# Both pairs of a chunk of gate and up units multiplied by quarters, and VectorE's weight sums placed at other points

**Profile.** The page is one execution under the profiler, slowest core; times in us unless marked ns, Lnnn a source line. Parts: engine busy times, 40 slices in busy tenths (PEclk is TensorE's granted clock), DMA queues, the critical chain, the costliest instruction groups (busy, mean ns, idle before and its releaser), DMA issues.

```text
span 4834.7 us, 80934 instructions; the slowest of 8 cores (4812.2 to 4834.7 us)
## 1 busy us (share of the span) xinstructions
PE 4776.9 (99%) x23168; PEld 2257.8 (47%) x23168; DVE 3561.9 (74%) x5625; ACT 2113.6 (44%) x3584; POOL 1616.3 (33%) x1683
## 2 busy tenths in 40 slices
PE   7999999999999999999999999999999999999999
PEld 4444444444444444444444444444444444444444
DVE  4477777777777777777787777777777777777776
ACT  5444444444444444444444444444444444444443
POOL 0133333333333333333333333333333333333332
PEclk9999999999999999999999999999999999999999
DMA  6554654554554554654657544544544544544544
GB/s 141 122 93 79 106 92 78 103 90 84 103 92 81 99 92 81 104 91 77 102 111 138 92 86 86 95 87 82 98 87 78 99 88 77 99 88 77 99 88 100
DMA packets 103289, 455.05 MB, mean 94 GB/s; under 512 B 11616, under 2 KB 11616, under 8 KB 77664
## 3 DMA queue, kind: packets, MB, share of 16 engines
q0 software_dynamic: 94752, 414.75, 50.1%
q1 hardware_dynamic: 8112, 35.13, 2.3%
HBM read 839.91 MB, written 24.64 MB: 179 GB/s over the span
## 4 chain that ended last, share of the span: by engine, by line
PE 97%; DMA 2%; DVE 1%; issue 0%; ACT 0%; POOL 0%; DVEq 0%; ACTq 0%; SPq 0%; POOLq 0%
PE psum L880 90%; PE psum L865 4%; PE psum L794 1%; PE psum L765 1%; DMA gu_sb<-x 1%; DMA gu_sb<-wgu 1%; PE psum L895 0%; PE psum L780 0%; DMA xnT<-s_spill 0%; DVE g_sb L603 0%; DVE tmp L611 0%; PE psum L755 0%; DVE h_sb L668 0%; POOL h_sb L263 0%; DVE wd_sb L555 0%
## 5 line engine op out<-in xcount | busy, mean ns | idle before, releaser
L880 PE MATMUL psum<-xnT,gu_sb 128*128 128x512 f16 x7168 | 1687.2, 380 | 0.0
L880 PE MATMUL psum<-wd_sb,h_sb 128*128 128x512 bf16 x7056 | 1533.2, 379 | 0.0
L880 PE MATMUL psum<-x_sums,gu_sb 128*128 128x512 f16 x6144 | 1455.9, 380 | 16.1 <-DVE tmp L611 16.1
L263 POOL TENSOR_TENSOR h_sb<-tmp 128x512 bf16<-128x512 f32 x512 | 640.0, 1265 | 2129.1 <-ACT tmp L459 1078.7
L611 DVE TENSOR_TENSOR tmp<-tmp,psum 128x512 f32<-128x512 f32 x1528 | 1021.0, 685 | 247.9 <-PE psum L880 235.8
L880 PEld LDWEIGHTS psum<-xnT,gu_sb 128*128 128x128 bf16 x7168 | 702.7, 98 | 808.8 <-issue 7.2
L452 ACT ACTIVATE tmp<-psum 128x512 f32<-128x512 f32 x1528 | 906.4, 599 | 396.6 <-PE psum L880 394.0
L880 PEld LDWEIGHTS psum<-wd_sb,h_sb 128*128 128x128 bf16 x7056 | 690.4, 98 | 832.5
L880 PEld LDWEIGHTS psum<-x_sums,gu_sb 128*128 128x128 bf16 x6144 | 601.3, 98 | 718.3 <-issue 25.4
L285 POOL TENSOR_TENSOR g_sb<-g_sb,tmp 128x512 f32<-128x512 f32 x488 | 604.9, 1269 | 793.6 <-DVE tmp L611 793.6
L421 ACT ACTIVATE psum<-psum 128x512 f32<-128x512 f32 x508 | 289.6, 581 | 760.7 <-PE psum L880 641.9
(11 more groups left out here) (99 smaller groups left out, 2859.4 us busy)
## 6 DMA issues: line engine op xcount, KB each, us to landing
gu_sb<-wgu POOLq DMA_DIRECT2D x192, 1024.0 KB, 9.1
wd_sb<-wd POOLq DMA_DIRECT2D x256, 512.0 KB, 11.4
gu_sb<-wgu POOLq DMA_DIRECT2D x128, 256.0 KB, 4.8
gu_sb<-wgu POOLq DMA_DIRECT2D x64, 512.0 KB, 6.6
gu_sb<-x SPq DMA_DIRECT2D x19, 512.0 KB, 4.8
s_spill<-h_sb SPq DMA_DIRECT2D x16, 512.0 KB, 2.9
xnT<-s_spill SPq DMA_DIRECT2D x16, 512.0 KB, 11.4
out<-x SPq DMA_DIRECT2D x15, 512.0 KB, 5.1
```

The lines of the kernel that those rows point to most:

```text
L263: g.tensor_tensor(m.H(blk, n), m.t(tg), m.t(tu), op=ALU.mult).then_inc(m.s_pl, 1)
L880: inst = p.matmul(out, lhs, rhs, start=(start and kt == 0), stop=(kt == 3), skip_group_check=True)
```

**Starting point.**

| what | value |
|---|---|
| time, median of 3 runs | 4859.22 us (4858.91 to 5426.22) |
| profiled execution: span of the slowest core | 4834.7 us (the cores: 4812.2 to 4834.7) |
| granted TensorE clock, core by core | 0.996 to 0.998 |
| busy: TensorE, VectorE, ScalarE, GpSimd | 99%, 74%, 44%, 33% |
| VectorE add into a copy of a bank, L611 | 685 ns |
| VectorE gu sum, 128x1024 bf16, L543 to L548 | 685 to 693 ns |
| VectorE h sum, 128x512 bf16, L695 | 423 ns |
| GpSimd multiply, 128x512, L263 | 1265 ns |
| TensorE idle for VectorE's L611 | 16.1 us |
| VectorE idle for the gu loads, at L543 | 19.7 us |

**Reference program.**

```python
def expert_step(acc, w):                 # 8 experts; x is [16384, 1024]
    wg, wu, wd = w                       # 1024x4096, 1024x4096, 4096x1024
    h = jax.nn.silu(x @ wg) * (x @ wu)
    return (acc + h @ wd, None)

xn = _layernorm(x, axis=-1)
s = _L0_attn_ref(xn, L0_attn_input_weights, L0_attn_output_weight)
g = _silu(_L0_ffn_ref(xn, L0_ffn_Wg, L0_ffn_Wu, L0_ffn_Wd))
x = x + s * g
```

**Patch.**

`kind` makes group 2 an `E` and group 3 an `O`, so the second pair also shares quarter products. The first-half multiplies of an `O` unit (`h_first`) go from VectorE to GpSimd. The sums of h of a pair stand together at the end of its `O` unit (`h_sums`); the gu sums stand at the heads of the two `D` units and in the second `O` unit; the wd sums stand in the second `O` unit, half at its head and half at its end. TensorE waits for each weight sum at the product that uses it. The loads of odd groups come in two pieces. Semaphores are named accordingly; unchanged lines are cut.

```diff
 def kind(unit):
-    return "D" if unit[0] == "D" else "EONN"[unit[3]]
+    return "D" if unit[0] == "D" else "EO"[unit[3] % 2]
...
+def in_pieces(n):
+
+    return n % 2 == 1 and n > 1
+
+
 def gu_count(n):
 
-    return sum(1 for i in range(n % NGU, n + 1, NGU) if i % GPC != GPC - 1)
+    return sum(1 for i in range(n % NGU, n + 1, NGU) if not in_pieces(i))
...
 
                 g.wait_ge(m.s_pr, pr(k, "v"))
                 g.wait_ge(m.s_cl, 4 * (N_O[k] + 1))
-                load_gu_rest(n - 1 + NGU)
-                if chunk(unit):
+                if n - 1 + NGU < NP * NG:
+                    load_gu_rest(n - 1 + NGU)
+                if chunk(unit) and unit[3] == 1:
                     load_wd(chunk(unit))
-            blocks = ((S3, "c21", 4, 5), (A22, "c22", 2, 3))
-            for blk, name, tg, tu in blocks[::-1] if kind(unit) == "N" else blocks:
+            def h_first(g01):
+                g.wait_ge(m.s_sl, sl(k, ("q0", "q1")[g01]))
+                g.wait_ge(m.s_q, qa(k, ("q21", "q12")[g01]))
+                g.tensor_tensor(m.H(A11, n - 1 + g01), m.q_x(g01, 0), m.q_x(g01, 1), op=ALU.mult).then_inc(m.s_ha, 1)
+
+            if kind(unit) == "O":
+                h_first(0)
+            for blk, name, tg, tu in ((A22, "c22", 2, 3), (S3, "c21", 4, 5)):
                 g.wait_ge(m.s_sl, sl(k, name))
                 g.wait_ge(m.s_c, ca(k, name + "_1"))
                 g.tensor_tensor(m.H(blk, n), m.t(tg), m.t(tu), op=ALU.mult).then_inc(m.s_pl, 1)
-            if kind(unit) == "E":
+            if n + NGU < NP * NG:
                 g.wait_ge(m.s_pr, PR0[k + 1])
-                load_gu_ahead(n + NGU)
-            elif n + NGU < NP * NG:
-                g.wait_ge(m.s_pr, PR0[k + 1])
-                load_gu(n + NGU)
+                if kind(unit) == "E":
+                    load_gu_ahead(n + NGU)
+                else:
+                    load_gu(n + NGU)
+            if kind(unit) == "O":
+                h_first(1)
             for f in SENDS.get(k, ()):
                 send(f)
...
             g01 = unit[3] % 2
             if N_O[k]:
-                a.wait_ge(m.s_ha, N_HA[k])
+                a.wait_ge(m.s_ha, N_HA[k] - 1 + g01)
             else:
...
                     if kind(UNITS[k - 1]) == "D":
                         a.wait_ge(m.s_pl, N_PL[k - 1] + t0 + x - 1)
                     else:
-                        a.wait_ge(m.s_pl, N_PL[k - 1] + (t0 // 2 if kind(UNITS[k - 1]) == "N" else 3 - t0 // 2))
+                        a.wait_ge(m.s_pl, N_PL[k - 1] + t0 // 2)
...
-    def gu_sums(n):
+    def gu_t1(n):
 
         w = lambda r: m.gu_sb[:, n % NGU, 1024 * r:1024 * (r + 1)]
-        if n % GPC == GPC - 1:
-            v.wait_ge(m.s_gx, 48 * (n // GPC + 1))
+        if in_pieces(n):
+            v.wait_ge(m.s_gx[n // 2 % 2], 32 * ((n // 2 + 1) // 2))
         else:
             v.wait_ge(m.s_gu[n % NGU], 16 * gu_count(n))
         v.tensor_tensor(w(T1), w(T3), w(B11), op=ALU.subtract).then_inc(m.s_cg, 1)
+
+    def gu_t3(n):
+
+        w = lambda r: m.gu_sb[:, n % NGU, 1024 * r:1024 * (r + 1)]
         v.wait_ge(m.s_cg, 4 * n + 1)
         v.tensor_tensor(w(T3), w(B22), w(T3), op=ALU.subtract).then_inc(m.s_cg, 1)
...
+    def gu_t2(n):
+
+        w = lambda r: m.gu_sb[:, n % NGU, 1024 * r:1024 * (r + 1)]
+        v.wait_ge(m.s_cg, 4 * n + 1)
         v.tensor_tensor(w(T2), w(B22), w(T1), op=ALU.subtract).then_inc(m.s_cg, 1)
+
+    def gu_t132(n):
+        gu_t1(n)
+        gu_t3(n)
+        gu_t2(n)
+
+    def gu_t4(n):
+
+        w = lambda r: m.gu_sb[:, n % NGU, 1024 * r:1024 * (r + 1)]
+        if in_pieces(n):
+            v.wait_ge(m.s_gr[n // 2 % 2], 16 * ((n // 2 + 1) // 2))
         v.wait_ge(m.s_cg, 4 * n + 3)
         v.tensor_tensor(w(T4), w(B21), w(T2), op=ALU.subtract).then_inc(m.s_cg, 1)
 
...
+    def gu_sums(n):
+        gu_t132(n)
+        gu_t4(n)
+
+    def wd_t1(n):
+        for r in (T3, B11, B22, B21):
+            v.wait_ge(m.s_wd[r], 16 * (n + 1))
+        v.tensor_tensor(m.wd(T1), m.wd(T3), m.wd(B11), op=ALU.subtract).then_inc(m.s_cw, 1)
+
+    def wd_t3(n):
+        v.wait_ge(m.s_cw, 4 * n + 1)
+        v.tensor_tensor(m.wd(T3), m.wd(B22), m.wd(T3), op=ALU.subtract).then_inc(m.s_cw, 1)
+
+    def wd_t2(n):
+        v.wait_ge(m.s_cw, 4 * n + 1)
+        v.tensor_tensor(m.wd(T2), m.wd(B22), m.wd(T1), op=ALU.subtract).then_inc(m.s_cw, 1)
+
+    def wd_t4(n):
+        v.wait_ge(m.s_cw, 4 * n + 3)
+        v.tensor_tensor(m.wd(T4), m.wd(B21), m.wd(T2), op=ALU.subtract).then_inc(m.s_cw, 1)
+
+    def h_sums(k, n):
+
+        h0 = 4 * (n - 1)
+        pair = (n - 1, n)
+        v.wait_ge(m.s_pl, N_PL[k + 1])
+        for i in pair:
+            v.tensor_tensor(m.H(S1, i), m.H(S3, i), m.H(A22, i), op=ALU.add).then_inc(m.s_hc, 1)
+        v.wait_ge(m.s_ha, n + 1)
+        for x, i in enumerate(pair):
+            v.wait_ge(m.s_hc, h0 + 1 + x)
+            v.tensor_tensor(m.H(S3, i), m.H(A11, i), m.H(S3, i), op=ALU.subtract).then_inc(m.s_hc, 1)
+        for i in pair:
+            v.tensor_tensor(m.H(S2, i), m.H(S1, i), m.H(A11, i), op=ALU.subtract).then_inc(m.s_hc, 1)
+        v.wait_ge(m.s_af, N_AF[k + 1])
+        for x, i in enumerate(pair):
+            v.wait_ge(m.s_hc, h0 + 5 + x)
+            v.tensor_tensor(m.H(S4, i), m.H(A12, i), m.H(S2, i), op=ALU.subtract).then_inc(m.s_hc, 1)
...
     def pair_sums(n):
-        i = n // GPC
+        i = n // 2
         if i:
...
 
         if kd == "D":
+            n = GPC * (chunk(unit) + 1)
+            if unit[3] == 0:
+                gu_sums(n + 1)
+                pair_sums(n)
+            else:
+                gu_sums(n + 2)
+                gu_t132(n + 3)
             for x in range(2):
...
-
-            n = GPC * (chunk(unit) + 1)
-            if unit[3] == 0 and n < NP * NG:
-                pair_sums(n)
-                gu_sums(n + 2)
         else:
             n = group(unit)
             lastc = chunk(unit) == NC - 1
+            second = unit[3] >= 2
+            wd_now = second and not lastc
             if k == 1:
                 for b in range(4):
...
-            def h_first(g01):
-                v.wait_ge(m.s_sl, sl(k, ("q0", "q1")[g01]))
-                if g01:
-                    v.wait_ge(m.s_q, qa(k, "q12"))
-                v.tensor_tensor(m.H(A11, n - 1 + g01), m.q_x(g01, 0), m.q_x(g01, 1), op=ALU.mult).then_inc(m.s_ha, 1)
-
             if kd == "O":
+                if wd_now:
+                    wd_t1(chunk(unit))
+                    wd_t3(chunk(unit))
+                    gu_t1(n + 1)
+                    gu_t3(n + 1)
                 add_q("q11", (0, 0), 5, "v", sn(k, "p"))
                 add_q("t21", (0, 1), 4, "w2", sn(k, "p"))
                 add_q("t22", (1, 1), 5, "g1", sn(k, "r1"))
+                if wd_now:
+                    gu_t2(n + 1)
+                    gu_t4(n + 1)
                 add_q("q22", (1, 1), 4, "w3", sn(k, "r1"), "t22")
                 add_q("q21", (0, 1), 5, "g2", sn(k, "r1"), "t21")
...
-                if kd == "O":
-                    h_first(0)
...
                 add_tmp("c21", m.c, "p4", 1, 4)
                 if kd == "O":
                     add_q("q12", (1, 0), 4, "w4", sn(k, "r0"))
             v.wait_ge(m.s_sl, sl(k, "a"))
             v.wait_ge(m.s_pr, pr(k, "p6", 1))
             v.tensor_tensor(m.H(A12, n), m.t(1), m.a(k, 1), op=ALU.mult).then_inc(m.s_af, 1)
-            if kd == "O":
-                h_first(1)
...
-            if not lastc:
-                if kd == "O":
-                    h_rest(n - 1)
-                h_s1(n)
-                if kd != "E":
-                    h_rest(n)
+            if kd == "O":
+                if unit[3] == 1:
+                    if chunk(unit) == 0:
+                        gu_t132(n + 2)
+                    gu_t4(n + 2)
+                    pair_sums(n + 1)
+                if not lastc:
+                    h_sums(k, n)
+                if wd_now:
+                    wd_t2(chunk(unit))
+                    wd_t4(chunk(unit))
             if unit[2] == 0 and unit[3] == 0:
                 quarter_sums(unit[1])
             if n == 0:
                 pair_sums(0)
                 gu_sums(2)
-            elif unit[3] == 0:
-                gu_sums(n + 1)
-            if unit[3] in (1, 2) and n + 2 < NP * NG:
-                gu_sums(n + 2)
-            if unit[3] >= 2 and not lastc:
-                wd_sums(chunk(unit), unit[3] - 2)
         for f in SCALES.get(k, ()):
             scale(f, 0, D, f + 1)
 
...
     for k, unit in enumerate(UNITS):
         kd = kind(unit)
         if kd == "D":
-            p.wait_ge(m.s_cw, 4 * (chunk(unit) + 1))
             p.wait_ge(m.s_hc, 4 * GPC * (chunk(unit) + 1))
         else:
             n = group(unit)
-            p.wait_ge(m.s_cg, 4 * (n + 1))
 
         def ready(q, x):
+            if kd != "D" and x == 0 and q in ("p1", "p3", "p2", "p4"):
+
+                p.wait_ge(m.s_cg, 4 * n + {"p1": 1, "p3": 2, "p2": 3, "p4": 4}[q])
```

(10 more changed lines are left out.)

**Forecast.** TensorE was taken to bound the kernel at 72.12 us a chunk. Gaps of 1.5 and 0.8 us less 0.4 us of saved columns gave 1.9 us for 63 chunks, 118 us: 4977 us, range 4890 to 5045.

**Effect.** The kernel now needs 1.6% more time.

The changed kernel took 4943.69 us (median of 4 runs, 4924.35 to 5019.93) against 4859.07 us. In some executions of both kernels cores show a lower granted clock (0.967 to 0.980 in the one profiled with the first result), so the ratios compare only the others, that profile is read only where its clock is full, and whole spans are taken from the second profile. The ratio is 1.016, 95% interval 1.010 to 1.022; measured again beside the experiments it was 1.014 (1.010 to 1.019). So the change makes the kernel slower, and by about 1.5%: a loss of over 2% is not shown, and the second interval excludes it.

The account below looks back on a forecast made before the run.

Parts of the forecast that it names:

- a loss of over 2%: Whole kernel: the outcome class slower by over 2%, given chance 0.60, against 0.38 for within 2%.
- Columns: TensorE, second pair: 16 full products (3.45 us) dropped, 28 half-wide ones (3.06 us) gained; 0.4 us a chunk saved, 25 us in all.
- The columns alone: Strongest way to the other side: queues have more slack, no gap opens, only columns count; 4832 us, not slower.
- The gap before the first quarter product that needs a VectorE add: Second quartered unit: `q11` ends near 6.2 us, TensorE reaches `g1` at 4.76 us; gap about 1.5 us.
- The share of GpSimd: Head of second quartered unit: GpSimd's multiplies, until 1.9 us, block VectorE's SBUF operations; gap 0.7 us without blocking, else 1.5.
- The gap before `p6` of the next unit: Unit behind the second quartered one: VectorE's second PSUM add ends at 9.4 us, `p6` wants it at 8.63; gap 0.8 us.
- The third unit: Unit with `pair_sums` and `h_sums` in a row: about even; a gap of 1 us there too would give 5040 us.
- The whole time: Whole kernel: 1.9 us lost in each of 63 chunks, 118 us; 4977 us predicted, range 4890 to 5045.

Follow-up runs that it names:

- the second profile: The changed kernel, unaltered, profiled again beside the experiments: fastest core 4876.8 us at granted clock 0.998, 72.88 us a chunk, ratio 1.014 to the kernel before.

**Why the prediction was right, and where its terms were off.**

**The main cause.** The change saves TensorE 0.39 us a chunk and opens gaps of 1.15 us, because VectorE and GpSimd, working in order, deliver what TensorE waits for too late: 1.09 us at the first quarter product that needs a VectorE add in the second quartered unit, 0.06 us in the unit behind it. A chunk takes 72.88 us in place of 72.12. With the two gu sums moved behind the urgent adds and the first-half multiplies back on VectorE, nothing else changed, there are no gaps, a chunk takes 71.73 us and the kernel 0.9965 times the time of before (0.995 to 0.998). The prediction had this mechanism, and its range held the time; it gave the most weight to a loss of over 2%, and the ratios of 1.016 and 1.014 do not show one.

**Columns: right.** The prediction counted 0.4 us a chunk, from 16 full products dropped for 28 half-wide ones. The kernel before and the changed one with its gaps removed show 72.12 - 71.73 = 0.39 us. (The columns alone would have given 4859 - 25 = 4834 us, not the 4832 written there.)

**The gap before the first quarter product that needs a VectorE add: right in kind, too large.** It was put at 1.5 us, 0.7 of it from the four weight sums ahead of that add and 0.8 from VectorE standing still for GpSimd. It is 1.09 us. The share of GpSimd is the mis-sized term: with its two multiplies cut to 16 columns the gap fell by only 0.30 us. The prediction took from the kernel before, behind its group 0 unit, that they run until 1.9 us into the next one. In the changed kernel they start 0.57 us earlier relative to the unit, and end at 1.3 us. No run isolates why, but the diff swaps their order there, `c22` ahead of `c21`, and in the kernel before a unit in that order, group 2, shows them done 0.8 us into the next (2459.10 + 2.50 - 2460.78):

```profile
2459.10 2.50 POOL L263 TENSOR_TENSOR h_sb<-tmp 128x512 bf16<-128x512 f32 x2 [8.09 <-ACT tmp L459]
2460.78 3.62 PE L880 MATMUL psum<-xnT,gu_sb 128*128 128x512 f16 x16
```

**The gap before `p6` of the next unit: this step failed.** The prediction let GpSimd's last multiply end near 3.6 us into the unit and got a gap of 0.8 us. It ends at 2.6 us (1092.42 - 1089.84), and the gap is 0.06 us. Without its own 1.27 us and the load issue of 0.58 us, the 3.6 us let the two multiplies ahead of it end some 1.8 us into the unit, as they do behind the quartered unit of the kernel before; in the changed kernel, in the other order, they are done 0.6 us in (1087.92 + 2.51 - 1089.84). That this spot is on the edge is true nonetheless: with the two gu sums moved behind the urgent adds and nothing else changed, 1.11 us of gap appeared there. The third unit, behind the first quartered pair, came out even, as predicted: the steps between quarter products leave no gap for it.

**The whole time: near by luck in part.** Where 1.9 us a chunk was forecast, 0.76 was measured. On the core that is the fastest with both kernels (4812.2 and 4876.8 us), 60 chunks away from the start, the change of pass and the end take 54.9 us longer: 0.76 us each makes 45.6, and the rest, which the prediction did not count, is TensorE waits that come in some chunks only. The two chunks at the change of pass add 7.9 us, and the start and the end 2.0. That is the 64.6 us between the fastest cores, against 118 us forecast. The median of 4944 us came nearer to the 4977 than that: the size was reached with one term over a third too large, one hardly there, and waits not foreseen.

**GpSimd's part, twice misjudged.** Once the result was known, I expected that moving the two gu sums behind the urgent adds would by itself bring 65 to 80 us. It brought 7 (4876.8 to 4870.0 us on the fastest core), little more than two executions differ. I also expected the first-half multiplies to be better off on GpSimd; back on VectorE they brought 28 us. Only both together brought 81 us.

**What to carry to other kernels.**

When the bounding engine is fed without a break, count for each result it waits for everything that stands ahead of it in the producer's queue, waits for loads included; 25 us of saved work went under in 1.15 us of gap a chunk. A gap that moves when one operation is moved has a second cause in series: change both before judging either (here the two moves saved 0.04 and 0.33 us a chunk alone, 1.15 together). Moving a multiply to the engine with more idle time lengthened the chain, as a sum of the busier engine was then held by it for 1.25 to 1.6 us.

**What the runs showed of the hardware.**

A VectorE operation with both inputs in SBUF can be held while GpSimd runs, and the profile shows that as duration, not as idle time. Two sums of h that take 0.75 us together took 2.36 us in the kernel with the gu sums moved, and 2.00 us in the changed kernel, where a GpSimd multiply of 1.28 us overlapped them. Only one sum of the pair was held, and it ended 0.29 us after the multiply: in the changed kernel the second (0.42 and 1.66 us), with the gu sums moved the first (2.02 and 0.41 us). GpSimd can be held as well: with the first-half multiplies back on VectorE, a GpSimd multiply that began 0.23 us after such a VectorE multiply took 1.58 us in place of 1.27. The Trainium skill ("SBUF — State Buffer", section "Who interferes with whom") says that a VectorE instruction with two SBUF inputs contends with a GpSimd instruction that reads SBUF, by an exclusive lock, with the order of issue deciding who waits. The rows agree on the contention. On the order they do not settle it: the held sums are recorded as begun 0.10 and 0.46 us before the multiply, and waited all the same. The VectorE adds that read PSUM kept at most 0.69 us in every kernel here.

Half-wide products cost about half: a chunk without gaps takes 71.73 us, with 304 full products of 0.2158 us and 56 half-wide ones, for which 6.12 us are left, 0.109 us each.
